# Attention over eight sequences: on diagonal blocks each 32-column tile of TensorE streams only the columns its rows can use

**Trace summary.** The page is one execution under the profiler, slowest core; times in us unless marked ns, Lnnn a source line. Parts: engine busy times, 40 slices in busy tenths (PEclk is TensorE's granted clock), DMA queues, the critical chain, the costliest instruction groups (busy, mean ns, idle before and its releaser), DMA issues.

```text
span 5649.7 us, 145780 instructions
## 1 busy us (share of the span) xinstructions
PE 5488.2 (97%) x57776; PEld 2674.3 (47%) x57776; DVE 4147.2 (73%) x10780; ACT 3455.2 (61%) x6979; POOL 934.9 (17%) x1905
## 2 busy tenths in 40 slices
PE   8999999999999999999799999999999999999998
PEld 3444444444444444433355555555555555555553
DVE  5888878787887888788566666666666777777774
ACT  4676666676666766666455655556555565555654
POOL 2222222222222222222000000000000001010100
PEclk9999999999999999999899999999999999999998
DMA  3333333233333333333100000000000000000000
GB/s 70 55 55 69 54 59 60 50 74 55 65 55 59 63 51 71 55 58 78 44 12 16 8 16 12 12 16 8 16 32 17 18 19 16 19 16 19 19 16 19
DMA packets 128519, 215.62 MB, mean 38 GB/s; under 512 B 40032, under 2 KB 40160, under 8 KB 127072
## 3 DMA queue, kind: packets, MB, share of 16 engines
q1 hardware_dynamic: 127840, 206.30, 18.0%
HBM read 45.73 MB, written 25.17 MB: 13 GB/s over the span
## 4 chain that ended last, share of the span: by engine, by line
PE 72%; ACT 11%; issue 10%; DVE 3%; POOL 3%; DMA 0%; POOLq 0%; SPq 0%; ACTq 0%; DVEq 0%
PE ps L571 23%; PE ps L700 14%; PE ps L821 10%; PE ps L1042 6%; PE ps L1005 5%; PE ps L906 3%; ACT pt L1259 3%; PE ps L898 3%; PE ps L923 3%; ACT gates L1457 1%; ACT sm L1376 1%; PE ps L1007 1%; PE ps L873 1%; PE ps L882 1%; POOL both L2101 1%
## 5 line engine op out<-in xcount | busy, mean ns | idle before, releaser
L1259 ACT ACTIVATE pt<-ps 128x1024 f32<-128x1024 f32 (+7 forms) x2048 | 1237.2, 653 | 620.9 <-PE ps L571 462.9
L700 PE MATMUL ps<-pt,va 128*32 128x512 f32 (+3 forms) x3072 | 1227.5, 487 | 19.9 <-POOL pt L2076 19.9
L700 PE MATMUL ps<-pt,ones 128*32 128x512 f32 (+3 forms) x6144 | 1237.0, 489 | 0.0
L700 PE MATMUL ps<-pt,vs 128*32 128x512 f32 (+3 forms) x3072 | 1231.0, 489 | 0.0
L1633 DVE CUSTOM_DVE_ANT_0 junk<-ps,causal 128x128 bf16<-128x128 f32 (+3 forms) x2048 | 977.8, 487 | 307.2 <-PE ps L571 291.2
L571 PE MATMUL ps<-kt,qt 96*32 96x512 bf16 (+3 forms) x12288 | 1017.0, 329 | 34.9 <-DVE mc L1633 15.9
L571 PE MATMUL ps<-qt,kt 98*32 98x512 bf16 (+3 forms) x12288 | 835.7, 328 | 22.0 <-ACT pt L1259 21.0
L1637 DVE TENSOR_REDUCE mc<-ps 128x1 f32<-128x512 f32 x1024 | 706.3, 690 | 159.2 <-PE ps L571 128.5
L2076 POOL TENSOR_SCALAR_AFFINE_SELECT pt<-pt 128x256 f32<-128x256 f32 x1024 | 467.2, 456 | 1941.1 <-ACT pt L1259 1939.5
L821 PE MATMUL ps<-wqkv,xs 128*128 128x512 f32 x1536 | 727.9, 603 | 0.0
L1376 ACT ACTIVATE sm<-sm,mxw 128x256 f32<-128x256 f32 (+1 forms) x1024 | 493.5, 484 | 241.0 <-DVE mxw L1802 239.6
(11 more groups left out here) (149 smaller groups left out, 8537.9 us busy)
## 6 DMA issues: line engine op xcount, KB each, us to landing
qt<-part SPq DMA_DIRECT2D x768, 64.0 KB, 2.4
kt<-part SPq DMA_DIRECT2D x768, 64.0 KB, 2.5
ya<-wy SPq DMA_DIRECT2D x128, 128.0 KB, 2.3
yb<-wy SPq DMA_DIRECT2D x128, 128.0 KB, 2.3
xs<-between_phases SPq DMA_DIRECT2D x32, 512.0 KB, 3.8
xt<-in_x SPq DMA_DIRECT2D x16, 512.0 KB, 6.5
between_phases<-z SPq DMA_DIRECT2D x16, 512.0 KB, 2.8
between_phases<-xo SPq DMA_DIRECT2D x16, 512.0 KB, 2.8
```

The source lines that it names most:

```text
L700: mmi = pe.matmul(ps[32 * q:32 * q + 32, 4 + half, lo - half * 512:hi - half * 512], w, probs(kb)[:, i, lo - first(kb):hi - first(kb)], st ...
L1259: act.activation(probs(kb)[:, i, kb * P - first(kb):1024 - first(kb)], ps[:, 2 * i:2 * i + 2, :].rearrange("p a q -> p (a q)")[:, kb * P:1 ...
```

**Starting point.**

| | before |
|---|---|
| time, median of 3 | 5651.06 us (5646.86 to 5652.34) |
| span of the profiled execution | 5649.7 us |
| TensorE matmul busy (PE) | 5488.2 us, 97%, 57,776 matmuls |
| TensorE weight load (PEld) | 2674.3 us, 47% |
| VectorE (DVE) | 4147.2 us, 73% |
| ScalarE (ACT) | 3455.2 us, 61% |
| GpSimd (POOL) | 934.9 us, 17% |
| matmuls kt, qt and qt, kt of line 571, last start | 2675.3 us and 2709.1 us |

**Reference program.**

```python
q1, q2, k1, k2 = [_heads(x, W, HS) for W in (Wq1, Wq2, Wk1, Wk2)]   # HS = 16
v = _heads(x, Wv, 2 * HS)
mask = tril(ones(t, t))
att1 = softmax(where(mask, einsum('bhqd,bhkd->bhqk', q1, k1) * scale, -inf))
att2 = softmax(where(mask, einsum('bhqd,bhkd->bhqk', q2, k2) * scale, -inf))
att = att1 - lam * att2
y = einsum('bhqk,bhkd->bhqd', att, v)
# ... group norm, projection, residual and layer norm, then the second part
```

**Change tried.** In a max piece that ends on the diagonal, tile q (queries 32q to 32q + 31 of the block) streams only the keys up to its last query, so `w - 32 * (3 - q)` columns in place of `w`. In a set of transposed scores on the diagonal, tile q (keys 32q to 32q + 31) starts at its own first query, `kb * P + 32 * q`. Pieces and scores off the diagonal stay as they were, and so do all other engines' operands. As columns are now left unwritten that the readers still read (and mask), banks 6 and 7 are cleared once at the start, and the counts of `const_ready` grow by one.

```diff
--- before.py
+++ after.py
@@ -562,7 +562,7 @@
         @block.tensor
         def _(pe):
             pe.wait_ge(w_ready, sent(TENSORS_A))
-            pe.wait_ge(const_ready, done(8))
+            pe.wait_ge(const_ready, done(9))
             pe.wait_ge(ident_ready, done(1))
...
@@ -656,14 +656,17 @@
                     pe.wait_ge(lv_done, done(b * 2 + k + 1))
 
             def piece(g, k, slot):
-                r, c0, w, _ = PIECES[k % 12]
+                r, c0, w, diag = PIECES[k % 12]
                 u, i = g % UNROLL, k // 12
                 if k == 0:
                     pe.wait_ge(op_ready[u], sent((g - u) * 3 + 12))
                 if slot >= 2:
                     pe.wait_ge(max_free, done(slot - 1))
-                in_columns(bank_of(slot), 0, w, qt[0:KDIM, u, i, r * P:(r + 1) * P],
-                           kt[0:KDIM, u, i, c0:c0 + w], True, True).then_inc(max_full, 1)
+                for q in range(4):
+                    n = w - 32 * (3 - q) if diag else w
+                    mmi = pe.matmul(ps[32 * q:32 * q + 32, bank_of(slot), 0:n], qt[0:KDIM, u, i, r * P + 32 * q:r * P + 32 * q + 32],
+                                    kt[0:KDIM, u, i, c0:c0 + n], start=True, stop=True)
+                mmi.then_inc(max_full, 1)
 
             def max_transpose(g, slot):
                 pe.wait_ge(nm_done, done(g + 1))
@@ -681,8 +684,11 @@
                 if g or kb or i:
                     pe.wait_ge(exp_done, done(g * 16 + 2 * kb + i - 1))
                 for half, lo, hi in halves(kb):
-                    mmi = in_columns(2 * i + half, lo - half * 512, hi - half * 512,
-                                     kt[0:KALL, u, i, kb * P:(kb + 1) * P], qt[0:KALL, u, i, lo:hi], True, True)
+                    for q in range(4):
+                        at = max(lo, kb * P + 32 * q)
+                        mmi = pe.matmul(ps[32 * q:32 * q + 32, 2 * i + half, at - half * 512:hi - half * 512],
+                                        kt[0:KALL, u, i, kb * P + 32 * q:kb * P + 32 * q + 32],
+                                        qt[0:KALL, u, i, at:hi], start=True, stop=True)
                 mmi.then_inc(st_full, 1)
 
             def values(g, kb, n):
...
@@ -1571,6 +1577,7 @@
         @block.vector
         def _(dve):
             dve.memset(mc[:, :, :, :], NEG).then_inc(const_ready, 1)
+            dve.memset(ps[:, 6:8, :], 0.0).then_inc(const_ready, 1)
...
```

More of the change, by code:

```diff
@@ L1209, in _ @@
             act.wait_ge(w_ready, sent(TENSORS_A))
-            act.wait_ge(const_ready, done(8))
+            act.wait_ge(const_ready, done(9))
             act.wait_ge(lam_ready, done(1))
@@ L1592, in _ @@
             dve.wait_ge(lam_ready, done(8))
-            dve.wait_ge(const_ready, done(8))
+            dve.wait_ge(const_ready, done(9))
             def residual(b, k, bank):
@@ L2018, in _ @@
             pool.memset(junk[:], 0.0).then_inc(const_ready, 1)
-            pool.wait_ge(const_ready, done(7))
+            pool.wait_ge(const_ready, done(8))
             pool.affine_select(out=causal[:], in_=causal[:], compare_op=ALU.is_ge, fill=NEG, base=512 - P,
```

**After the run.**

| | before | after |
|---|---|---|
| time, median of 4 | 5650.81 us | 5625.65 us |
| range | 5646.86 to 5652.34 us | 5618.07 to 5627.30 us |
| span of the profiled execution | 5649.7 us | 5625.5 us |

The account below looks back on a forecast made before the run. The prediction took TensorE's matmul stream to bound the first phase: 92 us of columns saved, 67 us on the chain, about half undone by waits, 34 us left. It forecast 5617 us, between 5570 and 5652, with chance 0.68 of faster.

Parts of the forecast that it names:

- That TensorE's stream bounds the phase: First phase: TensorE's matmul stream with short hand-overs sets the time; 73% of the chain of waits on matmuls, lines 571 and 700.
- That the tiles keep their own time: Diagonal sets: tile 0, early after a max piece, starts the next set; a score set gives tile 3 its share back.
- That 48 columns in the mean come out of each of 4,096 sets, 92 us: Diagonal max pieces and score sets of 128 heads: 48 columns saved per set at 0.47 ns each, 92 us.
- That 73% of it counts, and waits bring the tiles back in line and undo half of the rest, leaving 34 us: First phase: 67 of 92 us lie on the chain; waits for maxima and exponentials undo about half, a guess, leaving 34 us.
- That nothing else changes: Instruction count, bytes, VectorE and ScalarE work and second phase stay; clearing two banks adds one instruction at the start.
- The way to a slower kernel: Unequal tiles stop running side by side; each of 4,096 sets loses some 10 ns, 41 us, giving 5692 us; slower: chance 0.06.

**Why the prediction was right in time and sign, and which step failed.**

**The main cause.** The kernel became 25 us faster (5650.8 to 5625.7 us) because each of the four 32-column tiles of TensorE works through its own matmuls in its own time, and the two shortened kinds of set make up for each other: max pieces relieve tiles 0 to 2, transposed scores tiles 1 to 3. With the pieces alone shortened the kernel took 5644.5 us, with the scores alone 5648.6 us (before on that chip: 5649.6 us), a gain of 5 and 1 us, against 25 us for both. With 48 columns off every tile instead it took 5620.8 us, 29 us less, so tiles of unequal length lose almost nothing against equal ones.

**That TensorE's stream bounds the phase.** Right. Some tile streams for 19.46 of the 20.65 us of a head, an estimate from the starts in the trace before, with 0.417 ns a column in bf16 and 0.833 ns in fp32, and the chain of waits lay 78% on TensorE's matmuls between 300 and 2,600 us.

**That the tiles keep their own time.** Right; the prediction took it from two tiles whose starts lay 0.04 us apart and again 0.04 us apart a set later. After the change the profile shows it outright, on one max piece of 128 columns and the value set behind it in the program (start us, duration us):

```profile
1401.95 0.24 PE L667 MATMUL ps<-kt,qt 96*32 96x128 bf16 x3
1402.01 0.60 PE L706 MATMUL ps<-pt,ones 128*32 128x512 f32 x2
1402.02 0.18 PE L667 MATMUL ps<-kt,qt 96*32 96x32 bf16 x1
```

Tile 0 of the piece (32 columns), the first of its set in the program, starts last, even behind two tiles of the next set. In 71% of the 128-column pieces between 300 and 2,600 us tile 3 starts ahead of tile 0. The Trainium skill, page "TensorE: Matmul & The Clock Gate", section "Part 3: Packing small matmuls — row/col tiling", says that matmuls start and end in program order; the starts in this trace differ from that (the ends in it are modelled). By that rule tile 3, free early after a score set, would have had to wait for tile 0, and only a piece followed by a score set could have balanced, not a score set followed by a piece; no run prices that difference.

**That 48 columns in the mean come out of each of 4,096 sets, 92 us.** Right in kind, a little too large. It was sized at 0.47 ns a column, from a stretch of 1.02 us that held two hand-overs of some 0.07 us. At 0.417 ns it is 82 us, and the time in which any tile streams fell by 70 us.

**That 73% of it counts, and waits bring the tiles back in line and undo half of the rest, leaving 34 us.** This step failed, and that the sum came out near 25 us is luck. The tiles do fall in line at waits, but that costs little: 70 of 82 us of streaming survived, and an even removal gained only 4 us more than the change. What takes the rest is that TensorE, done sooner, waits longer. The time in which no tile streams rose from 1.19 to 1.55 us per head, 45 us in all: by 0.15 us ahead of score sets, which wait until ScalarE has read their banks, by 0.18 us ahead of max pieces, which wait until VectorE has read theirs, and by 0.03 us ahead of values.

Both engines were tried. With ScalarE's exponentials shortened in both kernels the change is worth 45 us (5596.9 to 5551.9 us) in place of 25; the idle time then grows by 0.15 us per head in place of 0.35, and ahead of score sets by 0.02 in place of 0.15. With half of VectorE's full reads left out in both kernels it is worth 35 us (5682.6 to 5647.4 us), little more over 25 than the spread of the times; the growth ahead of pieces shrinks from 0.18 to 0.04 us, but ahead of values it rises from 0.03 to 0.08 us. So the saved time is lost to both, and how they share it is known only roughly. ScalarE was busy only 61% of the whole span and 68% of 300 to 2,600 us, VectorE 81% of the latter; they matter by their place in the loop (TensorE fills a bank, the engine reads it, TensorE fills it again), not by their load alone.

**That nothing else changes.** Right. The number of matmuls is the same, 57,776, the last score set starts 24.3 us earlier (2709.1 to 2684.8 us), and that is the whole difference of the spans, 24.2 us. The extra clearing of two banks doesn't show.

**The way to a slower kernel**, sets whose unequal tiles no longer overlap, did not occur: equal tiles gained at most a few us more.

**What to carry to other kernels.**

Where small matmuls are packed side by side, add up what each tile of the array has to stream over a run of sets, and not the longest tile of each set: an unequal saving pays as far as another set near by is unequal the other way, and alone it is worth next to nothing. What such a saving is worth in time is then read from the engines that give the banks back, by their place in the loop; here 45 of 70 us were lost, nearly all in longer waits for ScalarE and VectorE, busy 68% and 81% of the time. When idle stretches are compared between two kernels, count all of them: a lower limit of 0.1 us would have shown a growth of 0.31 us per head ahead of score sets, where it was 0.15 us, as stretches of 0.08 us had grown past the limit. An engine with less to do can also come with a longer time, as its instructions may come to lie beside those of another that it holds up.

**What the runs showed of the hardware.**

- Matmuls on different 32-column tiles start in the order in which their tiles become free, not in program order. With the max pieces alone shortened, the lead of tile 0 over tiles 2 and 3 grew from 0.05 us to 0.08 us over a few sets and lasted until TensorE had to wait. Over all value sets between 300 and 2,600 us tile 0 starts 61 ns ahead of tiles 2 and 3 in the median, with the scores alone shortened 26 ns behind them, with both 8 ns ahead (11 ns in the kernel before).
- The increment for the reader sits on the last matmul of a set, in tile 3, and it doesn't come early where tile 3 is the shortest. In the score set of the last key block (128 columns in tile 0, 32 in tile 3) tile 3 ends by the trace 31 ns before tile 0 in the median, but these ends are modelled. The semaphore's own record shows it rising 39 to 69 ns after the modelled end of tile 0 in all 224 such sets between 300 and 2,600 us, and 47 to 152 ns after that of tile 3; in the kernel before, with equal tiles, it rises 16 to 68 ns after that of tile 3. So tiles start out of order, but the increment waits for the tiles ahead of its own in the program.
- GpSimd's select beside VectorE's product of two SBUF operands took 1.44 us in place of 0.41 us. The Trainium skill, page "SBUF — State Buffer", section "Summary: rules for kernel authors", says that of a VectorE instruction with two SBUF inputs and a GpSimd instruction that reads SBUF the second to issue waits until the first is done; the trace agrees (1404.15 to 1405.37 us for VectorE, 1404.19 to 1405.63 us for GpSimd). The kernel with half of VectorE's full reads left out had VectorE busy 247 us less between 300 and 2,600 us (1858 to 1611 us), yet 102 of its selects started during such a product in place of 21, and it was 33 us slower. TensorE's idle time ahead of the values, which wait for the selects, grew by 0.45 us per head, 58 us in all, against 28 us less ahead of max pieces; a kernel in which only the meetings are avoided was not run.
